# RWKV attention and a mixture of experts: the output projection as twelve products of rounded parts, the output bias added to x by DMA

## The chip, the cores and the metric

One core of one Trainium2 chip runs the whole kernel. The metric is device time in microseconds (us) of one execution. TensorE (PE) multiplies, VectorE (DVE), ScalarE (ACT) and GpSimd (POOL) work on tiles of 128 partitions, SyncE (SP) issues most DMAs.

## What is computed

x has the shape (4, 1024, 512). A layer of time mixing with a recurrence over time, then a layer of eight experts of which each token takes one, each followed by a layer norm:

```python
xk, xv, xr = (x_prev + (x - x_prev) * tm for tm in (tmk, tmv, tmr))
k, v, r = xk @ Wk.T + bk, xv @ Wv.T + bv, xr @ Wr.T + br
wkv = _wkv_scan(k, v, time_decay, time_first)      # a scan over time, per channel
out = (sigmoid(r) * wkv) @ Wo.T + bo
x = _layernorm(x + out)
idx = argmax(softmax(x @ wg)); gate = probs[idx]
x = _layernorm(x + gate * (x @ W[idx].T + b[idx]))
```

All is float32, and the errors allowed are too small for one product of rounded numbers.

## The kernel before

**Blocks.** The time-mixing half runs over 8 blocks of 512 tokens (4 batches, 2 halves), channels on the partitions, in 4 chunks (c) of 128 channels. Each engine has its own program, a `step(i)` written out by hand that `walk` calls for blocks 0 to 6; block 7 (`last`; block 6 is called `before`, block 5 `earlier`) is written out once more, interleaved with the routing. Per block, `project` makes K, V and R of each chunk in 12 products of 512 columns: the weights and the mixed x are each split into a rounded part (HI, type fp32r) and the rest (LO), and HI*HI, HI*LO and LO*HI are summed for four channel chunks. K, V and R have one PSUM bank each (kb, vb, rb), so `project(i, K, c+1)` waits until `distance(i, c)` on VectorE has read kb, V waits for `weigh_now` (evn_ready) and R for `denominator` (den_ready).

**VectorE in a step.** For each chunk it runs `recurrence` (two multiplications and two scans), `running_max` and `distance` of the next chunk, `cap_gate` and `denominator`. For each pair of chunks `try_guess`, `refine` and `result` turn a reciprocal guessed by ScalarE (`reciprocal_guess`, buffer `er`) into the result `rw`. Between them stand the mixing of the next block (`difference`, `mix_matrix`; mixing K waits for the last K product of this block, mixing R for the last R product) and the rows of the block before: `add_rows` adds the projected rows in PSUM to x, `bn_stats` and `bn_aggr` give mean and variance.

**Output projection.** `project_out(m, half, j)` makes 128 rows (j = 0 to 3) of block m during step m+1. Each tile is one bias product (ones times a split bias) and four products of whole float32 numbers, `rw` times `w_o`. Two PSUM banks (y_ps) are used in turn, so tile j+2 waits until VectorE has taken tile j (y_taken). Afterwards the rows are normed by ScalarE (`deviation`, `norm`), turned by TensorE and give router logits, and SP stores them to `x1_rows`.

**The last block.** Order on VectorE: result of the first pair, cap_gate(2), denominator(2), recurrence(3), one tile added, cap_gate(3), denominator(3), `try_guess`/`refine`/`result` of the second pair, then the sorting of the first 3072 tokens by expert (`early_columns` to `place_slots`), `expert_lo(0)`, `expert_lo(1)` and the ids of the rows to gather. TensorE runs project(R, 2), project_out(before, 0), project(R, 3), project_out(before, 1 to 3), the four tiles of the last block (`out_last`), then the turning of gathered rows. The expert weights are loaded and split meanwhile: `expert_hi(e)` on ScalarE (w_e_hi), `expert_lo(e)` on VectorE (w_e_lo). They go over buffers of the first half; `home(e)` gives experts 0 and 1 the places that come free first.

**Experts.** 39 tiles of 128 sorted rows, 17 of them full ones of one expert: gather by an indirect DMA, turn, split, 12 products, bias, norm, scatter. TensorE reads the place of the expert from `expert_full` and `slot_full`.

## Time and profile before

| | us |
|---|---|
| median of 3 runs | 641.59 |
| lowest, highest | 636.35, 644.02 |
| the profiled execution | 637.98 |
| its span, first to last instruction | 636.1 |
| mean granted TensorE clock | 0.974 of full |

Times below count from the start of the span. Steps 2 to 6 run from 134.11 to 401.76 (from the first instruction of recurrence(2, 0) to that of recurrence(7, 0)), the last block and the routing from there to about 482, the experts from 482 to the end. A row of a timeline has start, duration and, in brackets, the time that the engine sat idle before it and who ended it. TensorE instructions overlap, so a product is best costed from the start of one row to the start of the next.

### The profile page before, as it was taken

The page shows a single profiled execution, that of the slowest core. Times are in us where ns is not written, and L with a number is a line of the kernel's source. Part 1 is how long each engine was busy: PE and PEld are TensorE (multiplying, and loading weights), DVE is VectorE, ACT ScalarE, POOL GpSimd, SP SyncE. Part 2 cuts the span into 40 slices and gives each one's busy share as a digit, 9 for nine tenths or more (in the row PEclk, how much of TensorE's full clock was granted, in tenths as well). Part 3 has the DMA queues.
Part 4 walks back from the last instruction along what each step waited for, and adds up shares of the span by engine and source line. Part 5 has one row for each costly group of instructions (what it writes and reads, how often), then busy time and mean ns, then how long its engine had stood idle before and what let it go on. Part 6 is the DMA issues. An engine that isn't in the chain of part 4 may idle for free. (4 is left out here: it accounts for less than half of the span.)

```text
span 636.1 us, 8971 instructions
## 1 busy us (share of the span) xinstructions
PE 576.3 (91%) x2484; PEld 425.3 (67%) x2485; DVE 546.4 (86%) x875; ACT 409.4 (64%) x759; POOL 265.1 (42%) x209
## 2 busy tenths in 40 slices
PE   1687879999999999999999999999998999999991
PEld 1465656676767668767866876876466778777771
DVE  7978899998999999899899989878997789755671
ACT  5636465487665757647765674836958776876782
POOL 2154445443542443544255244421041565655541
PEclk9887989999999999999999999989989999999997
DMA  8130010031013104102110400617653786766650
GB/s 303 35 127 2 0 67 0 2 116 60 24 37 130 34 1 132 49 16 99 66 33 15 152 34 0 231 35 265 195 177 126 211 236 201 246 208 199 212 179 0
DMA packets 36566, 67.64 MB, mean 106 GB/s; under 512 B 8560, under 2 KB 8560, under 8 KB 36532
## 3 DMA queue, kind: packets, MB, share of 16 engines
q1 hardware_dynamic: 30292, 48.29, 23.1%
q0 software_dynamic: 6240, 18.94, 9.3%
q8 instruction: 16, 0.26, 0.2%
q14 instruction: 18, 0.15, 0.1%
HBM read 50.17 MB, written 18.88 MB: 109 GB/s over the span
## 5 line engine op out<-in xcount | busy, mean ns | idle before, releaser
L1108 POOL TENSOR_TENSOR mixed<-unsplit,mixed 128x1024 fp32r<-128x1024 f32 x44 | 106.7, 2445 | 149.7 <-ACT mixed L764 149.7
L512 PE MATMUL kb<-mixed,w_kvr 128*128 128x512 f32 x384 | 98.5, 407 | 21.6 <-DVE w_kvr L1450 13.8
L512 PE MATMUL vb<-mixed,w_kvr 128*128 128x512 f32 x384 | 102.6, 418 | 12.5 <-DVE evn L1282 12.5
L694 PE MATMUL y_ps<-w_e_hi,xgT 128*128 x312 | 108.3, 406 | 3.3 <-DVE yo L1745 2.4
L512 PE MATMUL rb<-mixed,w_kvr 128*128 128x512 f32 x384 | 100.7, 412 | 3.3 <-DVE ee L1296 3.3
L512 PEld LDWEIGHTS kb<-mixed,w_kvr 128*128 128x128 f32 x384 | 73.6, 195 | 40.6 <-issue 13.5
L530 PE MATMUL y_ps<-w_o,rw 128*128 128x512 f32 x224 | 100.6, 592 | 0.0
L512 PEld LDWEIGHTS vb<-mixed,w_kvr 128*128 128x128 f32 x384 | 74.1, 198 | 33.7 <-DVE evn L1282 15.7
L512 PEld LDWEIGHTS rb<-mixed,w_kvr 128*128 128x128 f32 x384 | 73.3, 193 | 25.1 <-issue 5.7
L1118 POOL TENSOR_TENSOR ee<-ee,state 128x512 f32<-128x512 f32 x32 | 35.0, 1094 | 108.8 <-DVE state L1266 108.1
L1233 DVE SCALAR_TENSOR_TENSOR unsplit<-diff,vec,xb 128x512 f32<-128x512 f32 x96 | 65.8, 746 | 8.0 <-PE kb L512 6.0
L694 PEld LDWEIGHTS y_ps<-w_e_hi,xgT 128*128 128x128 f32 x312 | 58.7, 188 | 18.4 <-issue 6.5
L530 PEld LDWEIGHTS y_ps<-w_o,rw 128*128 128x128 f32 x224 | 42.5, 190 | 42.5 <-issue 40.7
L764 ACT ACTIVATE mixed<-unsplit 128x1024 fp32r<-128x1024 f32 x48 | 50.6, 1054 | 17.5 <-DVE unsplit L1233 17.5
L694 PE MATMUL y_ps<-w_e_lo,xgT 128*128 x156 | 61.5, 394 | 0.0
L779 ACT ACTIVATE e<-state 128x512 f32<-128x512 f32 x32 | 20.2, 631 | 64.2 <-DVE state L1250 64.2
L1745 DVE SCALAR_TENSOR_TENSOR yo<-y_ps,xg,yo 128x512 f32<-128x512 f32 x39 | 29.2, 749 | 15.2 <-PE y_ps L694 12.8
L1070 ACT ACTIVATE yo<-yo,nmr,rstd 128x512 f32<-128x512 f32 x39 | 31.8, 816 | 15.9 <-DVE nmr L1752 8.2
L1243 DVE TENSOR_TENSOR_SCAN state<-kb,state,wdec 128x512 f32<-128x512 f32 x32 | 40.3, 1261 | 1.3 <-ACT state L805 1.3
L1266 DVE TENSOR_TENSOR_SCAN state<-eb,state,e 128x512 f32<-128x512 f32 x32 | 40.8, 1274 | 0.4 <-ACT state L814 0.4
L1273 DVE TENSOR_TENSOR_SCAN state<-eb,state,ev 128x512 f32<-128x512 f32 x32 | 40.3, 1258 | 0.0
L1120 POOL TENSOR_TENSOR evn<-evn,state 128x512 f32<-128x512 f32 x32 | 38.1, 1190 | 2.4
(238 smaller groups left out, 1016.7 us busy)
## 6 DMA issues: line engine op xcount, KB each, us to landing
bias<-b_experts SPq DMA_DIRECT2D x39, 256.0 KB
w_e_raw<-w_experts SPq DMA_DIRECT2D x8, 1024.0 KB, 7.9
rows<-x SPq DMA_DIRECT2D x28, 256.0 KB, 2.6
x_rows<-rows SPq DMA_DIRECT2D x28, 256.0 KB, 2.1
xb<-xT SPq DMA_DIRECT2D x4, 1026.0 KB, 5.5
xb<-xT SPq DMA_DIRECT2D x3, 1024.0 KB, 5.1
w_raw<-w_square SPq DMA_DIRECT2D x2, 1024.0 KB, 10.4
xb<-xT SPq DMA_DIRECT2D x2, 512.0 KB, 5.4
```

Of the source, the lines that this page charges most:

```text
L512: mm = pe.matmul(bank, w_kvr[m][:, a, h, o:o + P], mixed[m][:, bb, h, :], start=(k == 0), stop=(k == 3 * CH - 1))
L530: mm = pe.matmul(y_ps[:, j % 2, :], rw[:, half, c, j * P:(j + 1) * P], w_o[:, c, :], start=False, stop=(c == CH - 1))
L694: mm = pe.matmul(y_ps[:, n % 2, :], xgT[n % 3][:, a, c, :], w[:, bass.ds(p, 1), c, :].rearrange("p u o -> p (u o)"), start=(c == 0 and (a, ...
L764: act.activation(mixed[m][:, HI, 2 * hp:2 * hp + 2, :], unsplit[m][:, LO, 2 * hp:2 * hp + 2, :], ACT.Copy).then_inc(mixed_hi, 1)
L1070: act.activation(yo[n][:], yo[n][:], ACT.Identity, bias=nmr2[:, n:n + 1], scale=rstd2[:, n:n + 1]).then_inc(out_ready, 1)
L1108: pool.tensor_tensor(mixed[m][:, LO, 2 * hp:2 * hp + 2, :], unsplit[m][:, LO, 2 * hp:2 * hp + 2, :], mixed[m][:, HI, 2 * hp:2 * hp + 2, :] ...
L1118: pool.tensor_tensor(ee[:, p, b, :], ee[:, p, b, :], state[:, b, SB, 0:TB], ALU.add).then_inc(den_added, 1)
L1120: pool.tensor_tensor(evn[:, p, b, :], evn[:, p, b, :], state[:, b, SA, 0:TB], ALU.add).then_inc(num_added, 1)
L1233: ins = dve.scalar_tensor_tensor(out=unsplit[m][:, LO, h, :], in0=diff[:, h, :], scalar=vec[:, VEC_MK + m, h:h + 1], in1=xb[:, h, 0:TB], o ...
L1243: dve.tensor_tensor_scan(state[:, c % 2, SQ, 1:], kb[:], wdec[:, c:c + 1].to_broadcast([P, TB]), state[:, c % 2, SQ, 0:1], ALU.max, ALU.ad ...
L1266: dve.tensor_tensor_scan(state[:, c % 2, SB, 1:], eb[:], e2[:, c % 2], state[:, c % 2, SB, 0:1], ALU.mult, ALU.add).then_inc(b_scanned, 1)
L1273: dve.tensor_tensor_scan(state[:, c % 2, SA, 1:], eb[:], ev2[:], state[:, c % 2, SA, 0:1], ALU.mult, ALU.add).then_inc(a_scanned, 1)
```

## The change

- The output projection has 12 products of rounded parts for each tile, as K, V and R have, and no bias product. `result` writes over its reciprocal in `er`; ScalarE rounds it (`result_hi`), VectorE takes the rest (`result_lo`), which again writes over `er`. The buffers of the second pair are one set for both halves, so `reciprocal_guess(i, 1)` waits until all tiles of block i-1 are projected.
- In a step, `result_hi(m, 1)` stands on ScalarE after enter_ab(i, 1) and `result_lo(m, 1)` on VectorE after distance(i, 2), ahead of `difference`; `result_hi(i, 0)` after enter_ab(i, 3) and `result_lo(i, 0)` after distance(i+1, 0). w_o is split at the start (two copies on ScalarE ahead of the steps, two subtractions on VectorE in step 0); its LO part takes the free end of the place of xb, where the weights of expert 7 go later.
- The bias bo is added to x in DRAM: SP copies each block of x to `x_biased` (1 MB, DRAM to DRAM), GpSimd issues a DMA of bo, repeated over 512 rows, that accumulates on it, between leave(i, 0) and leave(i, 1), and SP loads the rows from there. The splitting of bo and its two DMAs go.
- Statistics: `add_rows` sums its output (accum_out), `average` makes the negative mean, and ScalarE makes the variance by a Square with accumulator for each tile; bn_stats and bn_aggr go.
- The last block: experts lie at their own index; 6 is loaded and split first (`expert_hi(6)` after gate_r(last, 2), `expert_lo(6)` before cap_gate(last, 2)), 0 and 1 after R is done, 4 and 5 only when all rows are projected, 7 is loaded only then. Two tiles of the last block are begun with the first pair's products (`out_first`, `out_second`). TensorE reads one index for each tile of experts in place of two.

The core of the diff:

```diff
--- before.py
+++ after.py
...
+        rw_hi_at = {(0, 0): first_at, (1, 0): rw_at, (0, 1): rw_at + 2 * pair, (1, 1): rw_at + 2 * pair}
+        rw_hi = {hp: place(f"rw_hi{hp[0]}{hp[1]}", [P, 2, TB], F32R, at=at) for hp, at in rw_hi_at.items() if hp != (1, 1)}
+        rw_lo = {hp: place(f"rw_lo{hp[0]}{hp[1]}", [P, 2, TB], F32R, at=at + pair) for hp, at in rw_hi_at.items() if hp != (1, 1)}
+        er = {hp: place(f"er{hp[0]}{hp[1]}", [P, 2, TB], F32, at=at + pair) for hp, at in rw_hi_at.items() if hp != (1, 1)}
+        for parts in (rw_hi, rw_lo, er):
+            parts[1, 1] = parts[0, 1]
...
+            def copy_block(n, half):
+                sp.dma_start(sum_block[n], x_block[n]).then_inc(x_copied[half], 16)
...
-            load_experts((0, 1))
+            load_experts((6,))
+            sp.wait_ge(x_summed[0], BATCH * 16)
             load_rows(last - 1, (0, 1))
             store_rows(last - 2, (2, 3))
             load_rows(last - 1, (2, 3))
             sp.wait_ge(k_filled, CHUNKS)
-            load_experts((2, 3))
+            load_experts((0, 1))
             sp.wait_ge(v_filled, CHUNKS)
-            load_experts((4, 5))
+            load_experts((2, 3, 4, 5))
...
             sp.wait_ge(num_added, CHUNKS)
+            sp.wait_ge(x_summed[1], BATCH * 16)
             for j in range(TPB):
-                sp.dma_start(rows_last[:, j], x_v[last * TPB + j]).then_inc(last_loaded, 16)
-            load_experts((6, 7))
+                sp.dma_start(rows_last[:, j], sum_v[last * TPB + j]).then_inc(last_loaded, 16)
             store_rows(last - 1, range(TPB))
+            sp.wait_ge(y_filled, TILES)
+            load_experts((7,))
...
-            def bias_out(bank):
-                pe.matmul(bank, ones[:], bo2[:], start=True, stop=False)
+            def out_pair(bank, half, p, j):
+
+                for c in range(2 * p, 2 * p + 2):
+                    hi, lo = (part[half, p][:, c % 2, j * P:(j + 1) * P] for part in (rw_hi, rw_lo))
+                    w_lo_c = w_o_lo[c // 3][:, c % 3, :]
+                    pe.matmul(bank, hi, w_o[:, c, :], start=(c == 0), stop=False)
+                    pe.matmul(bank, hi, w_lo_c, start=False, stop=False)
+                    mm = pe.matmul(bank, lo, w_o[:, c, :], start=False, stop=(c == CH - 1))
+                return mm
 
             def project_out(n, half, j):
 
...
-                bias_out(y_ps[:, j % 2, :])
-                for c in range(CH):
-                    mm = pe.matmul(y_ps[:, j % 2, :], rw[:, half, c, j * P:(j + 1) * P], w_o[:, c, :],
-                                   start=False, stop=(c == CH - 1))
+                for p in range(PAIRS):
+                    mm = out_pair(y_ps[:, j % 2, :], half, p, j)
                 mm.then_inc(y_filled, 1)
...
+            def out_first(j):
+
+                pe.wait_ge(wkv_done, last * 2 + 1)
                 if j == 0:
                     pe.wait_ge(den_ready, CHUNKS)
-                elif j == 1:
+                else:
                     pe.wait_ge(evn_ready, CHUNKS)
-                else:
-                    pe.wait_ge(y_taken, last * TPB + (j - 1))
-                bias_out(bank)
-                for c in range(CH):
-                    mm = pe.matmul(bank, rw[:, HALVES - 1, c, j * P:(j + 1) * P], w_o[:, c, :], start=False, stop=(c == CH - 1))
+                out_pair(last_banks[j], 1, 0, j)
+
+            def out_second(j):
+                pe.wait_ge(wkv_done, last * 2 + 2)
+                out_pair(last_banks[j], 1, 1, j).then_inc(y_filled, 1)
+
+            def out_last(j):
+                pe.wait_ge(wkv_done, last * 2 + 2)
+                pe.wait_ge(y_taken, last * TPB + (j - 1))
+                for p in range(PAIRS):
+                    mm = out_pair(last_banks[j], 1, p, j)
                 mm.then_inc(y_filled, 1)
...
-            out_last(0)
+            out_first(0)
+            out_first(1)
+            out_second(0)
             turn_rows(before, 0)
-            out_last(1)
+            out_second(1)
...
-            def reciprocal_guess(i, p):
+            def reciprocal_guess(i, half, p):
 
                 g = i * 2 + p
+                er_p = er[half, p]
+                if not isinstance(i, int) or i + p > 1:
+                    act.wait_ge(y_filled, (i + p - 1) * TPB)
                 act.wait_ge(den_ready, i * CH + (2 * p + 2))
-                act.activation(er[:, p], ee[:, p], ACT.Ln, scale=2.0 ** -LN_SHIFT).then_inc(den_ln, 1)
+                act.activation(er_p[:], ee[:, p], ACT.Ln, scale=2.0 ** -LN_SHIFT).then_inc(den_ln, 1)
...
+            def result_hi(i, half, p):
+
+                act.wait_ge(rw_raw, i * 2 + (p + 1))
+                act.activation(rw_hi[half, p][:], er[half, p][:], ACT.Copy).then_inc(rw_rounded, 1)
...
-                act.activation(rstd[:, two], stats[:, two, 1], ACT.Ln, bias=eps_t[:]).then_inc(var_ln, 1)
+                wait(act, logits_done, n * TPB)
+                for j in range(2 * h, 2 * h + 2):
+                    wait_apart(act, squares_done, n * TPB + j)
+                    act.activation(x1T[:].rearrange("p c q -> p (c q)"), rows[:, j], ACT.Square, bias=mean[:, j:j + 1],
+                                   accum_out=rstd[:, j:j + 1]).then_inc(squares_done, 1)
+                wait_apart(act, squares_done, n * TPB + (2 * h + 2))
+                act.activation(rstd[:, two], rstd[:, two], ACT.Ln, bias=eps_t[:], scale=1.0 / H).then_inc(var_ln, 1)
...
+            reciprocal_guess(last, 1, 0)
 
             act.wait_ge(k_filled, CHUNKS)
-            expert_hi(0)
             entry_weight(last, 3)
             decay(last, 3)
             weight(last, 3)
             enter_ab(last, 3, *here)
+            result_hi(last, 1, 0)
             gate_r(last, 2)
-            expert_hi(1)
+            expert_hi(6)
 
             gate_r(last, 3)
-            reciprocal_guess(last, 1)
+            reciprocal_guess(last, 1, 1)
             act.wait_ge(a_scanned, CHUNKS)
             deviation_before(0)
+            result_hi(last, 1, 1)
             norm(before, 0)
             act.wait_ge(r_filled, CHUNKS)
-            expert_hi(2)
-            expert_hi(3)
+            expert_hi(0)
+            expert_hi(1)
             deviation_before(1)
             norm(before, 1)
             move_turned(before, 0)
-            expert_hi(4)
-            expert_hi(5)
+            expert_hi(2)
+            expert_hi(3)
             move_turned(before, 1)
-            act.wait_ge(y_filled, last * TPB)
-            expert_hi(6)
             deviation_last(0)
             norm_last(0)
             move_turned(before, 2)
             move_turned(before, 3)
+            act.wait_ge(y_filled, TILES)
+            expert_hi(4)
             deviation_last(1)
             norm_last(1)
+            expert_hi(5)
...
+            def add_out_bias(n, batch, half):
+
+                wait_apart(pool, x_copied[half], batch * 16 + 16)
+                pool.dma_start(sum_block[n], bo[0:1, :].rearrange("u h -> (u h)").partition_broadcast(TB),
+                               accum_op=ALU.add).then_inc(x_summed[half], 16)
...
-                dve.scalar_tensor_tensor(out=rw[:, half, 2 * p:2 * p + 2, :], in0=evn[:, p], scalar=-1.0,
-                                         in1=er[:, p], op0=ALU.mult, op1=ALU.mult).then_inc(wkv_done, 1)
-
-            def add_rows(n, j, bank=None):
+                dve.scalar_tensor_tensor(out=er[half, p][:], in0=evn[:, p], scalar=-1.0,
+                                         in1=er[half, p][:], op0=ALU.mult, op1=ALU.mult).then_inc(rw_raw, 1)
+
+            def result_lo(i, half, p):
+
+                dve.wait_ge(rw_rounded, i * 2 + (p + 1))
+                dve.tensor_tensor(rw_lo[half, p][:], er[half, p][:], rw_hi[half, p][:].bitcast(F32), ALU.subtract).then_inc(wkv_done, 1)
...
+                dve.scalar_tensor_tensor(out=rows[:, j], in0=rows[:, j], scalar=1.0, in1=y_ps[:, j % 2, :],
+                                         op0=ALU.mult, op1=ALU.add, accum_out=row_sum[:, j:j + 1]).then_inc(y_taken, 1)
+
+            def average(n, h):
+                two = slice(2 * h, 2 * h + 2)
+                dve.wait_ge(y_taken, n * TPB + (2 * h + 4))
+                dve.tensor_tensor(mean[:, two], row_sum[:, two], share[:], ALU.mult).then_inc(stats_done, 2)
...
             result(last, 1, 0)
+            expert_lo(6)
             cap_gate(last, 2)
             denominator(last, 2)
 
             recurrence(last, 3)
-            add_before(0)
+            result_lo(last, 1, 0)
+            add_rows(before, 0)
             cap_gate(last, 3)
             early_counts_of_tiles()
             denominator(last, 3)
-            add_before(1)
-            average_before(0)
+            add_rows(before, 1)
+            average(before, 0)
             early_limits()
             gates(0, EARLY, gate_e, 1)
-            try_guess(last, 1)
-            refine(last, 1)
+            try_guess(last, 1, 1)
+            refine(last, 1, 1)
             result(last, 1, 1)
 
-            add_before(2)
+            add_rows(before, 2)
+            result_lo(last, 1, 1)
             early_columns()
-            add_before(3)
-            average_before(1)
+            add_rows(before, 3)
+            average(before, 1)
...
```

## Rows read from the trace of the kernel before

**Rows 1.** Stretches: us, PE, PEld, DVE, ACT, POOL busy (x), clock, DMA share, GB/s.
```profile
134.11:401.76 267.65, 264.69 (x1134) 192.79 (x1133) 252.53 (x328) 174.18 (x304) 117.96 (x71) 1.00 0.18 59
...
57.50:62.80 5.30, 5.28 (x12) 4.18 (x13) 5.26 (x5) 2.23 (x5) 3.34 (x3) 0.50 0.00 0
```
**Rows 2.** Waits of VectorE in steps 2 to 6: total us, times, longest.
```profile
DVE unsplit L1233 <- PE kb L512: 4.2, 5, 1.0
DVE rb L1289 <- ACT rb L771: 3.3, 5, 0.7
DVE rows L1326 <- PE y_ps L530: 2.0, 5, 0.7
DVE unsplit L1233 <- PE rb L512: 1.9, 5, 0.5
```
**Rows 3.** Timeline of TensorE in step 2: start us, us, [idle before <-releaser].
```profile
150.68 3.02 PE L512 MATMUL kb<-mixed,w_kvr 128*128 128x512 f32 x12 [1.07 <-DVE state L1250]
...
181.08 3.59 PE L530 MATMUL y_ps<-w_o,rw 128*128 128x512 f32 x8
184.11 3.32 PE L512 MATMUL vb<-mixed,w_kvr 128*128 128x512 f32 x12
187.26 2.88 PE L512 MATMUL kb<-mixed,w_kvr 128*128 128x512 f32 x12
189.99 2.89 PE L512 MATMUL vb<-mixed,w_kvr 128*128 128x512 f32 x12
```
**Rows 4.** Timeline of VectorE in step 2.
```profile
157.15 0.70 DVE L1289 TENSOR_SCALAR rb<-rb 128x512 f32<-128x512 f32 x1 [0.67 <-ACT rb L771]
...
171.57 1.28 DVE L1336 BATCH_NORM_STATS2 bn<-rows 128x6 f32<-128x512 f32 x2
172.77 0.42 DVE L1340 BATCH_NORM_AGGREGATE stats<-bn 128x2 f32<-128x6 f32 x2
173.10 0.67 DVE L1289 TENSOR_SCALAR rb<-rb 128x512 f32<-128x512 f32 x1
```
**Rows 5.** Groups by line, whole span: rest of a rounding, copy, square, expert_lo.
```profile
L1444 DVE TENSOR_TENSOR mixed<-unsplit,mixed 128x1024 fp32r<-128x1024 f32 x4 | 4.8, 1218 | 0.0
L764 ACT ACTIVATE mixed<-unsplit 128x1024 fp32r<-128x1024 f32 x48 | 50.6, 1054 | 17.5 <-DVE unsplit L1233 17.5
L1064 ACT ACTIVATE squares<-yo,mean 128x512 f32<-128x512 f32 x39 | 27.9, 716 | 3.0 <-DVE mean L1748 2.7 <-issue 0.3
L1562 DVE TENSOR_TENSOR w_e_lo<-w_e_raw,w_e_hi 128x2048 fp32r<-128x2048 f32 x8 | 17.9, 2284 | 0.0
```
**Rows 6.** Timeline of VectorE in the last block and the sorting.
```profile
435.50 1.23 DVE L1319 SCALAR_TENSOR_TENSOR rw<-evn,er 128x1024 f32<-128x1024 f32 x1
438.31 0.70 DVE L1289 TENSOR_SCALAR rb<-rb 128x512 f32<-128x512 f32 x1 [1.59 <-ACT rb L771]
...
452.36 0.68 DVE L1550 SCALAR_TENSOR_TENSOR rows<-rows,y_ps 128x512 f32<-128x512 f32 x1
...
467.61 0.17 DVE L1661 TENSOR_SCALAR ids_full<-lists_ps 128x17 uint32<-128x17 f32 x1
```
**Rows 7.** Timeline of ScalarE in the same stretch.
```profile
432.08 1.90 ACT L957 ACTIVATE w_e_hi<-w_e_raw 128x2048 fp32r<-128x2048 f32 x1
...
446.43 1.06 ACT L833 ACTIVATE er<-ee 128x1024 f32<-128x1024 f32 x1 [2.90 <-DVE ee L1296]
...
480.19 0.58 ACT L1060 ACTIVATE xgT<-kb 128x512 fp32r<-128x512 f32 x1
```
**Rows 8.** Timeline of TensorE in the same stretch.
```profile
439.80 3.03 PE L512 MATMUL rb<-mixed,w_kvr 128*128 128x512 f32 x12 [0.94 <-DVE ee L1296]
...
465.70 5.29 PE L640 MATMUL y_ps<-w_o,rw 128*128 128x512 f32 x8
...
476.58 0.64 PE L539 MATMUL t_ps<-ident,rows 128*128 128x128 f32 x4
```
**Rows 9.** Timeline of GpSimd in step 2: the gap between two of its chunks.
```profile
201.21 1.09 POOL L1118 TENSOR_TENSOR ee<-ee,state 128x512 f32<-128x512 f32 x1 [8.38 <-DVE state L1266]
```

205 lines of the change are left out of this document (94 added, 111 removed).

## Prediction

> **What bounds the kernel now.** I read the stretches first, then the waits of VectorE, then the timelines of a step and of the last block. In steps 2 to 6 TensorE is busy 264.7 of 267.7 us and VectorE 252.5 [rows 1]: 52.9 and 50.5 of a step of 53.5 us. Both are nearly full, so a gain on TensorE alone can bring little more than VectorE's idle time. That idle time is in four waits, 11.4 us in five steps, 2.3 a step [rows 2]. Two of them (mixing K on the last K product, cap_gate(1) on the gate of R; 7.5 us) lie in one short stretch: TensorE starts project(K, 3) when distance(2) is done, at 150.68, having itself waited 1.07 [rows 3], and cap_gate(1) starts at 157.15 [rows 4]. In these 6.5 us run two projections and a gate, and no tile of the output. The other two (rows on y_ps, mixing R on the last R; 3.9 us, 0.8 a step) come after three or four tiles of the output projection. From the last block on the chain is another: VectorE and ScalarE take turns up to the result of the second pair, VectorE sorts without a pause, and the ids of the rows to gather are out at 467.61 [rows 6].
>
> **The steps.** A tile of the output projection costs 3.03 us for its four float32 products (181.08 to 184.11), and the projection behind it takes 3.15 in place of 2.73 (184.11 to 187.26, and 187.26 to 189.99) [rows 3]; the bias product is one of twelve such, 0.23. The new tile is twelve rounded products, 2.73. It saves 3.03 + 0.42 + 0.23 - 2.73 = 0.95 us, 3.8 a step, and TensorE falls to 49.1.
>
> VectorE, a step: bn_stats and bn_aggr go, 1.53 us for two rows (171.57 to 173.10) [rows 4], 3.1 for four. Two small averages and four reads of accumulators come; the aggregates beside them (0.42 for two [rows 4]) are the nearest row, so between 0 and 1.2, I take 0.5. Two result_lo come at 1.2 us, as the same subtraction of the same size [rows 5], 2.4. So its work stays as it is: -3.1 + 0.5 + 2.4 = -0.2. What counts is where it lies. The result_lo of the second pair stands in the stretch of 6.5 us that TensorE and ScalarE set, and fills the wait there: it is free, and the two waits there shrink with it. If that cover were gone it would cost 1.2. The other result_lo is paid in full. The waits on y_ps and on R vanish, since TensorE comes to them three tiles, 2.9 us, earlier: -0.8. Step: -3.1 + 0.5 + 1.2 - 0.8 = -2.2. ScalarE gets four squares of 0.72 and two copies of 1.05 [rows 5], 5 to 6 us on 34.8 of 53.5 [rows 1]. Most lie in its idle time; two squares stand ahead of the rstd that `shift` waits for, 0.3 late. I take -1.9 a step, -9.5 for five. The bounds are -2.5 (every wait gone, and the work 0.2 less), -12.5 in all, and -1.0 (the free result_lo is paid after all), -5.
>
> Start, steps 0 and 1: step 1 loses the same work without the waits, -1.3; step 0 gets a result_lo and has no statistics, +1.2; the splitting of bo, an instruction of VectorE, goes, and that of w_o is work in waits: -0.7. Together -0.8.
>
> GpSimd issues a DMA between leave(i, 0) and leave(i, 1), where it idles 8.38 us [rows 9], and denominator(i, 1) needs leave(i, 1) only some 10 us later. No trace row shows an accumulating DMA; between nothing and 8.4 us it costs nothing, and I take nothing. SP's copy and wait for the sum stand behind load_x, with rows needed half a step later. The DMA share is 0.18 [rows 1]; with the copy (1 MB read and written) and the sum it may triple, still free.
>
> **The last block.** Four places, in order.
> (a) expert_lo(6) stands before cap_gate(2) and waits for expert_hi(6). On ScalarE that stands behind result_hi(last, 0), which waits for `result` to end at 436.7 [rows 6]: 436.7 + 1.05 (copy) + 0.6 (gate) + 1.9 (expert_hi [rows 7]) = 440.25. Then expert_lo, 2.25 [rows 5]: cap_gate(2) starts at 442.5, not 438.31 [rows 6]: +4.2. Queued behind it are denominator(2), so project(R, 3), and all of the chain.
> (b) result_lo(last, 0) lies before denominator(3): +1.2, with accumulators denominator(3) is 5.6 late, at 451.9.
> (c) reciprocal_guess(last, 1) now also waits until TensorE has projected the fourth tile of `before`, whose LO part it overwrites. TensorE was idle 6 us before project(R, 3), which starts at 443.9. After an idle time of 3.5 us it ran at half clock for 5.3 us [rows 1]; so this projection takes 4.3 to 5.3, not 2.9 [rows 8], and tiles 1, 2, 3 follow at 2.73 and end about 456.8. The guess starts there, not at 446.43 [rows 7]: +10.4. (At full clock only the bank sets it: tile 1 taken at 452.6, tile 3 done at 455.5.)
> (d) Behind `result`, at +10.4, ScalarE rounds (1.05) and VectorE subtracts (1.2), less 0.6 that the added row covers: early_columns and so the ids come 12.1 late, 479.7 for 467.61 [rows 6].
> (e) TensorE then has two tiles left; before, the first took 5.29 at a falling clock [rows 8], now 2.7 to 4.3, so the last turned rows come at 487.0 for 476.58, +10.4. ScalarE before needed 3.6 us from there to the first gathered tile (480.19 [rows 7]). Now expert_hi(4) and (5) stand between, 1.9 each: +3.8, +14.2 in all. The stretch from there on (three expert_lo, biases) has the same work, and experts are bound by TensorE. The load of expert 7, issued near 487, has until about 495; the deviation ahead of the last block adds 0.8, one index read less for each tile gives back 0.5 at most. I take +14.5; bounds +10 (full clock, 4 and 5 hidden) and +18.
>
> **Sum.** -9.5 - 0.8 + 14.5 = +4.2 us. The profiled execution took 637.98 us (span 636.1 and 1.9 around it), which becomes 642.2. Its time is 3.6 below the median 641.59, so the median after is 645.8, say 646. Within the bounds: -12.5 - 0.8 + 10 = -3.3 to -5 - 0.8 + 18 = +12.2, 638 to 654.
>
> **The rivals.**
> *The clock falls in the steps* (slower). TensorE gets idle time in each step: 53.5 - 1.9 - 49.1 = 2.5 us, at K 3, V 1 and V 2. If one such gap takes the clock to half for the two projections behind K 3, as after 3.5 us idle (0.50 [rows 1]), the stretch of 6.5 us grows by 1.5 to 4.8 us, paid by VectorE: +7.5 to +24 in five steps, 654 to 670. It decides from +0.4 us a step. Against: after 1.07 us idle the projection took 3.02 at clock 1.00 [rows 1, 3]; I expect no gap over 1.5. The Trainium skill, "TensorE: Matmul & The Clock Gate", section on oscillation, says that idle gaps between bursts of products throttle the engine again each time; the trace agrees only for its long gaps.
> *The end is covered* (faster). If ScalarE's and VectorE's order lets (c) and (e) overlap with work that was late anyway, the end costs only (a), (b) and the result's split, +6; with the waits of the steps all gone the change is -7, 634.5. It decides where the end costs under 4. Against: VectorE runs from 452.36 to 467.61 without an idle bracket [rows 6], there is no slack to eat.
> *The DMA on GpSimd is dear* (slower). If issuing takes over 16 us, leave(i, 1) holds up denominator(i, 1), each us above it seven times; 20 us would be +28, 674. For it: nothing in the trace bounds it. Against: the cover of 8.4 us and more.
> The Trainium skill, "SBUF — State Buffer", section "Who interferes with whom", says that a VectorE instruction with two SBUF inputs shuts out a GpSimd one that reads SBUF; result_lo is such an instruction. By that rule GpSimd loses 2.4 us a step more, of 53.5 in which it is busy 23.6 [rows 1]: the sum would be the same. No row here tells the two apart.
> *The end is worse than summed* (expert 7 late, low clock in more tiles): +8 more, 654.
>
> **Chances.** Forecast 0.50, clock 0.14, covered end 0.15, DMA 0.06, worse end 0.15. The range holds forecast, covered end and the near side of the two slower ones: 634 to 656. A measurement of this kernel can tell about 1%, 6.4 us, from no change. Faster by more needs the covered end: 0.13. Slower by more (above 648) takes the slow rivals and the upper tail of the forecast: 0.37. Same: 0.50.
>
> **What would show it.** A step of 51.6 us, VectorE busy 50, its waits on y_ps and R at zero, result_lo ahead of `difference` without adding to the 6.5 us; if the step is above 53, the clock column tells of the clock, a late denominator(1) of GpSimd. cap_gate(2) of the last block behind expert_lo(6) and 4.2 later, the guess released by y_ps, the ids 12 later counted from recurrence(7, 0), the first expert product 14 later. I am wrong if the stretch from recurrence(7, 0) to the first expert product (401.76 to 482) grows by under 10 us, or if five steps save less than 5 or more than 13.

## The result, and the profile after

The changed kernel takes 651.66 us (median of 10 runs, 650.75 to 655.88), the kernel before 639.74 on the same chip (10 runs, 635.0 to 644.47): a ratio of 1.0199, 95% interval 1.016 to 1.0239. It is slower by 12 us; 646.0 was forecast, with 634 to 656 as the range. The forecast was a growth of 4.2 us, so the measured one is nearly three times as large.

Its profiled execution has a span of 651.3 us against 636.1. Of these 15.2 us some 3 belong to the two executions and not to the change: the one before lies 1.8 us under its median, the one after (653.06 us) 1.4 above. Where the 15.2 us are, cut at the first instruction of recurrence(2, 0), of recurrence(7, 0) and at the first expert product:

| stretch | before | after | difference | forecast |
|---|---|---|---|---|
| start, steps 0 and 1 | 134.11 | 132.74 | -1.4 | -0.8 |
| steps 2 to 6 | 267.65 | 262.27 | -5.4 | -9.5 |
| recurrence(7, 0) to first expert product | 80.59 | 100.70 | +20.1 | +14.5 |
| experts | 153.75 | 155.6 | +1.8 | 0 |

The stretches after, with the columns of [rows 1] (length, busy time of each engine with its instructions, granted clock, DMA share, GB/s): steps 2 to 6, then project(last, R, 3), then list_full.

```profile
132.74:395.01 262.27, 250.12 (x1200) 204.67 (x1200) 256.26 (x328) 197.51 (x353) 121.68 (x76) 1.00 0.38 101
439.25:444.52 5.27, 5.27 (x13) 4.21 (x14) 5.27 (x7) 0.00 (x0) 2.65 (x2) 0.54 0.47 173
...
471.12:476.11 4.99, 4.99 (x28) 4.99 (x27) 4.63 (x4) 2.66 (x3) 0.00 (x0) 0.53 0.02 3
```

In the steps TensorE is busy 250.1 us where it was 264.7, VectorE 256.3 where it was 252.5: the two have changed places, and VectorE is now the busier one. The clock stayed at 1.00 there. In the last block it fell to about half again and again. The waits of VectorE in the five steps (total, times, longest) that answer to [rows 2]:

```profile
DVE rb L1342 <- ACT rb L796: 1.8, 5, 0.4
DVE nmr L1398 <- ACT rstd L881: 0.7, 4, 0.2
```

Of 11.4 us of waits 2.5 are left. But its work did not stay as it was: from the timeline of step 2, the two averages on VectorE, and what GpSimd ran beside them (each of its two entries with x2 is a pair of subtractions of 2.4 us):

```profile
170.67 0.97 DVE L1393 TENSOR_TENSOR mean<-row_sum,share 128x2 f32<-128x2 f32 x1
...
184.74 0.57 DVE L1393 TENSOR_TENSOR mean<-row_sum,share 128x2 f32<-128x2 f32 x1
```

```profile
169.20 4.80 POOL L1153 TENSOR_TENSOR mixed<-unsplit,mixed 128x1024 fp32r<-128x1024 f32 x2 [6.78 <-ACT mixed L789]
...
182.87 4.77 POOL L1153 TENSOR_TENSOR mixed<-unsplit,mixed 128x1024 fp32r<-128x1024 f32 x2 [4.84 <-ACT mixed L789]
```

An instruction of two columns takes 0.97 and 0.57 us. Both times it ends where the first subtraction of the pair must end (169.20 + 2.4 = 171.6; 182.87 + 2.4 = 185.3). In the last block, where GpSimd stood idle, the same instruction took 0.16 us (at 448.32 and 464.61).

The last block on VectorE, to be read with [rows 6]; the bracket is the idle time before the row:

```profile
400.68 0.16 DVE L1398 TENSOR_TENSOR nmr<-mean,rstd 128x2 f32<-128x2 f32 x1 [1.90 <-ACT rstd L881]
...
435.57 2.29 DVE L1599 TENSOR_TENSOR w_e_lo<-w_e_raw,w_e_hi 128x2048 fp32r<-128x2048 f32 x1 [3.50 <-ACT w_e_hi L1000]
437.78 0.69 DVE L1342 TENSOR_SCALAR rb<-rb 128x512 f32<-128x512 f32 x1
...
446.93 0.69 DVE L1349 SCALAR_TENSOR_TENSOR ee<-rb,ee 128x512 f32<-128x512 f32 x1
...
455.18 1.23 DVE L1356 TENSOR_TENSOR ee<-ee,er 128x1024 f32<-128x1024 f32 x1 [5.41 <-ACT er L863]
...
476.31 0.17 DVE L1704 TENSOR_SCALAR ids_full<-lists_ps 128x17 uint32<-128x17 f32 x1
...
494.13 0.69 DVE L1771 TENSOR_TENSOR xgT<-kb,xgT 128x512 fp32r<-128x512 f32 x1 [10.67 <-ACT xgT L1106]
```

On ScalarE, with [rows 7]: the guess, the two expert_hi ahead of the first gathered tile, and that tile:

```profile
452.91 1.06 ACT L861 ACTIVATE er<-ee 128x1024 f32<-128x1024 f32 x1 [7.68 <-PE y_ps L537]
...
487.48 1.90 ACT L1000 ACTIVATE w_e_hi<-w_e_raw 128x2048 fp32r<-128x2048 f32 x1
...
491.73 1.89 ACT L1000 ACTIVATE w_e_hi<-w_e_raw 128x2048 fp32r<-128x2048 f32 x1
493.52 0.57 ACT L1106 ACTIVATE xgT<-kb 128x512 fp32r<-128x512 f32 x1
```

And on TensorE, with [rows 8]: logits and project(last, R, 0) at the start of the block, project(last, R, 3), the second half of the first split tile, logits(before, 0) with its wait, list_full, the first expert product.

```profile
401.28 1.06 PE L564 MATMUL lists_ps<-wgs,x1T 128*128 128x8 f32 x8 [1.80 <-ACT x1T L891]
...
402.58 4.58 PE L525 MATMUL rb<-mixed,w_kvr 128*128 128x512 f32 x12
...
439.25 5.27 PE L525 MATMUL rb<-mixed,w_kvr 128*128 128x512 f32 x12 [7.33 <-DVE ee L1349]
...
461.33 0.80 PE L535 MATMUL rb<-w_o,rw_hi 128*128 128x512 f32 x1 [5.67 <-DVE rw_lo L1376]
...
469.84 1.03 PE L564 MATMUL eb<-wgs,x1T 128*128 128x8 f32 x8 [3.53 <-ACT x1T L891]
...
471.12 4.99 PE L686 MATMUL lists_ps<-place_k,place_early 128*128 128x32 f32 x24
...
495.71 0.78 PE L717 MATMUL y_ps<-w_e_hi,xgT 128*128 x1
```

Places (a), (c) and (e) of the prediction are these waits: 3.50 us for expert_hi(6), a guess that TensorE's y_ps releases after 7.68 us of idle time, 10.67 us for the gathered tile. Behind its gaps TensorE came back at about half clock: project(R, 3) behind 7.33 us took 5.27 for 3.03 [rows 8], list_full behind 3.53 (a wait for x1T just ahead of it) 4.99 for 2.83. The profile gives a granted clock of 0.61 for the 4.4 us of project(R, 0), 0.50 for the half tile at 461.33 and 0.50 for out_last(2), at 475.95.

### The profile page after: what moved, and what is told of

The parts are those of the page before. It is cut to its first block and busy times, and to the rows that moved or that the text cites. A ratio compares the mean times of both kernels' runs of the same rounds, so it can differ in the third digit from the quotient of the medians.

```text
span 651.3 us, 9262 instructions
## 1 busy us (share of the span) xinstructions
PE 557.2 (86%) x2580; PEld 449.4 (69%) x2581; DVE 556.3 (85%) x874; ACT 443.8 (68%) x824; POOL 274.5 (42%) x217
## 5 line engine op out<-in xcount | busy, mean ns | idle before, releaser
L525 PE MATMUL vb<-mixed,w_kvr 128*128 128x512 f32 x384 | 99.7, 410 | 19.8 <-DVE evn L1335 19.8
L525 PE MATMUL rb<-mixed,w_kvr 128*128 128x512 f32 x384 | 98.0, 406 | 10.2 <-DVE ee L1349 9.9
L717 PEld LDWEIGHTS y_ps<-w_e_hi,xgT 128*128 128x128 f32 x312 | 59.4, 190 | 16.5 <-issue 4.0
L789 ACT ACTIVATE mixed<-unsplit 128x1024 fp32r<-128x1024 f32 x48 | 50.7, 1056 | 13.2 <-DVE unsplit L1286 12.4
L535 PE MATMUL y_ps<-w_o,rw_hi 128*128 128x512 f32 x120 | 49.4, 411 | 0.0
L536 PE MATMUL y_ps<-w_o_lo,rw_hi 128*128 128x512 f32 x120 | 48.3, 403 | 0.0
L537 PE MATMUL y_ps<-w_o,rw_lo 128*128 128x512 f32 x120 | 48.1, 401 | 0.0
L1234 POOL DMA_INDIRECT xg<-x_rows,ids_full x17 | 18.8, 1107 | 56.7 <-DVE ids_full L1704 31.6
L1171 POOL TENSOR_TENSOR evn<-evn,state 128x512 f32<-128x512 f32 x32 | 40.6, 1268 | 1.9
## 6 DMA issues: line engine op xcount, KB each, us to landing
w_raw<-w_square SPq DMA_DIRECT2D x2, 1024.0 KB, 10.4
```

Source lines behind the costliest of these rows:

```text
L525: mm = pe.matmul(bank, w_kvr[m][:, a, h, o:o + P], mixed[m][:, bb, h, :], start=(k == 0), stop=(k == 3 * CH - 1))
L535: pe.matmul(bank, hi, w_o[:, c, :], start=(c == 0), stop=False)
L536: pe.matmul(bank, hi, w_lo_c, start=False, stop=False)
L537: mm = pe.matmul(bank, lo, w_o[:, c, :], start=False, stop=(c == CH - 1))
L717: mm = pe.matmul(y_ps[:, n % 2, :], xgT[n % 3][:, a, c, :], w[:, bass.ds(p, 1), c, :].rearrange("p u o -> p (u o)"), start=(c == 0 and (a, ...
L789: act.activation(mixed[m][:, HI, 2 * hp:2 * hp + 2, :], unsplit[m][:, LO, 2 * hp:2 * hp + 2, :], ACT.Copy).then_inc(mixed_hi, 1)
```

## The experiments

Two numbers of each run's profile are followed: the mean of steps 3 to 6 (step 2 came out at 52.5 in some profiles and at 53.4 in others of kernels whose steps are the same, so it is left out), and the stretch from recurrence(7, 0) to the first expert product. The stretch is good to about half a us: in the five kernels with the last block of the changed one (after, e1, e8, e11 and, but for a moved shift, e6) it is 100.2 to 101.2. Each comes from one profiled execution. Ratios are to the kernel before on the same chip.

| kernel | us | ratio, 95% interval | steps 3 to 6 | stretch |
|---|---|---|---|---|
| before | 639.74 | 1 | 53.47 | 80.6 |
| after | 651.66 | 1.0199 (1.016 to 1.0239) | 52.45 | 100.7 |
| e1 average of one input | 653.74 | 1.0198 (1.0137 to 1.0259) | 52.45 | 100.5 |
| e8 average by column | 650.69 | 1.0183 (1.0136 to 1.0229) | 52.14 | 101.2 |
| e11 no bias at all | 652.45 | 1.0189 (1.0133 to 1.0246) | 52.44 | 100.2 |
| e12 float32 products | 648.79 | 1.0154 (1.01 to 1.0208) | 52.26 | 98.0 |
| e14 before + sums | 636.67 | 0.9962 (0.993 to 0.9995) | 53.25 | 80.3 |
| e15 before + bias by DMA | 634.98 | 0.9918 (0.9884 to 0.9952) | 52.52 | 83.0 |
| e13 before + both | 633.09 | 0.9898 (0.9849 to 0.9947) | 52.29 | 80.3 |
| e2 expert_lo(6) late | 647.45 | 1.0095 (1.0059 to 1.0132) | 52.44 | 95.4 |
| e3 own place of the last pair | 648.48 | 1.0125 (1.0063 to 1.0186) | 52.44 | 94.9 |
| e4 expert_hi(4), (5) late | 651.89 | 1.0169 (1.0105 to 1.0232) | 52.45 | 97.0 |
| e5 second tile before R, 3 | 652.94 | 1.0204 (1.016 to 1.0248) | 52.45 | 100.5 |
| e6 shift late | 651.34 | 1.0181 (1.0138 to 1.0223) | 52.45 | 100.8 |
| e7 e2 to e6 and e8 | 642.79 | 1.0057 (1.0033 to 1.0081) | 52.14 | 90.5 |
| e9 e7, R, 0 before the logits | 642.40 | 1.006 (1.0024 to 1.0095) | 52.09 | 90.0 |
| e10 e9, last tiles before the lists | 642.75 | 1.0049 (1.0022 to 1.0076) | 52.18 | 89.5 |
| e16 float32 products, orders of e7 | 643.24 | 1.0055 (1.0027 to 1.0082) | 52.26 | 87.9 |

### The steps: which part gains

**The average (e1, e8).** My theory from the rows above was the one the prediction had cited a page for: two inputs from SBUF against a running GpSimd instruction. e1 takes one input away:

```diff
-                dve.tensor_tensor(mean[:, two], row_sum[:, two], share[:], ALU.mult).then_inc(stats_done, 2)
+                dve.tensor_scalar(mean[:, two], row_sum[:, two], -1.0 / H, None, ALU.mult).then_inc(stats_done, 2)
```

> The changed kernel with one line different: average multiplies row_sum by the constant -1/H (one tensor input) instead of by the tensor share (two tensor inputs). In the changed kernel the two averages of a step took 0.96 and about 0.55 us, in the last block 0.16. Theory A (the two-input form waits for GpSimd's running subtraction): both take 0.16 here too, a step is 1.1 to 1.2 us shorter, five steps 5.5 to 6 us less than 262.27, the whole 5 to 7 us less. Theory B (the average waits for the accumulator's read just ahead of it, whatever its form): the averages stay at 0.5 to 1 us and the time stays as it is. Theory C (the time is real but covered): the averages shrink and the waits behind them grow by as much, nothing gained.

The same two rows of step 2 in the timeline of e1:

```profile
170.56 0.98 DVE L1393 TENSOR_SCALAR mean<-row_sum 128x2 f32<-128x2 f32 x1
...
184.63 0.57 DVE L1393 TENSOR_SCALAR mean<-row_sum 128x2 f32<-128x2 f32 x1
```

Nothing changed: theory A in this form fell. e8 makes the average one column at a time, two instructions of 128x1 with one input:

```diff
+                for j in range(2 * h, 2 * h + 2):
+                    dve.tensor_scalar(mean[:, j:j + 1], row_sum[:, j:j + 1], -1.0 / H, None, ALU.mult).then_inc(stats_done, 1)
```

> The changed kernel with each average of two columns made as two instructions of one column each, 128x1. With one tensor input or two, the average of two columns took 0.98 and 0.56 us, and ended both times when the running subtraction of GpSimd must have ended (start of its pair plus half of 4.8). Theory A (the instruction of two columns takes both of VectorE's port pairs, which GpSimd holds; one column can't be read in halves): four instructions of 0.16 in a step, 0.9 us less a step, 4 to 5.5 us in all. Theory B (any instruction of VectorE that reads and writes SBUF alone, after an accumulator's read, waits for GpSimd): the first of the two columns still takes 0.5 to 1.0, nothing gained or 0.3 us a step lost.

Its group by line (instructions, busy time, mean ns of one, idle time before):

```profile
L1394 DVE TENSOR_SCALAR mean<-row_sum 128x1 f32<-128x1 f32 x22 | 2.3, 145 | 0.2
```

And in step 2, with GpSimd's pair of subtractions running from 169.52 to 174.31 us:

```profile
170.91 0.21 DVE L1394 TENSOR_SCALAR mean<-row_sum 128x1 f32<-128x1 f32 x2
```

145 ns each, with GpSimd working as before. So it was neither the accumulator ahead of it nor "any SBUF instruction", but a form. The Trainium skill, "SBUF — State Buffer", section "Who interferes with whom", has both halves of it: a VectorE instruction with two SBUF inputs shares a port pair with GpSimd, and a `tensor_scalar` in a mode that uses both ports takes the same pair, so that the later of the two blocks until the other ends. The Trainium skill, "VectorE: DVE Perf Modes", section "Mode 2×_2P", says that this mode reads a tensor in two halves, one through each port; that a single column can't be halved, and so stays out of the mode, is my conclusion from it. The three kernels agree (0.97, 0.98 and 0.145 us), but no run here shows the mode itself. VectorE's work shrank by 1.0 us a step (256.3 to 251.2 in five), the step by 0.31. VectorE's waits in the five steps grew from 2.5 to 6.4 us: for the gate of R from 1.8 to 3.2, for rstd behind ScalarE's squares from 0.7 to 2.5, for project(K) from nothing to 0.7. TensorE waits too (10.2 us, 4.7 of them for x1T from ScalarE). So in this kernel no engine is the bound alone: VectorE, ScalarE and TensorE wait for one another. Theory A in kind, a third of its size; the whole moved by less than the intervals can tell.

**The transfers (e11).** The copies, the sum and its issue on GpSimd taken out, the rows loaded from x.

```diff
-                add_out_bias(i, s.batch, s.half)
-                    copy_block(i + 1, 1 - s.half)
-        sum_v = x_biased.rearrange("(n p) h -> n p h", p=P)
+        sum_v = x.rearrange("b (n p) h -> (b n) p h", p=P)
```

> The changed kernel without adding bo at all: no copy of x, no accumulating DMA on GpSimd, the rows are loaded from x itself. It leaves a part of the computation out, so its time is only a measure of what the transfers cost. Theory A (as forecast, the copy, the sum and their issue on GpSimd lie under other work): the same time within 0.3%, the steps the same to 0.1 us. Theory B (the 16 MB more of traffic, or GpSimd's issue of 1.00 us a step, hold something up): 2 to 7 us less.

```profile
135.05:397.31 262.26, 250.15 (x1200) 204.69 (x1200) 256.27 (x329) 197.45 (x353) 116.86 (x71) 1.00 0.18 61
```

The DMA share falls from 0.38 to 0.18, the five steps from 262.27 to 262.26. In the steps the transfers are free, as forecast.

**The products (e12).** Rounding undone: four float32 products of `er` and w_o, no result_hi, no result_lo, no split of w_o.

```diff
-                    pe.matmul(bank, hi, w_o[:, c, :], start=(c == 0), stop=False)
-                    pe.matmul(bank, hi, w_lo_c, start=False, stop=False)
-                    mm = pe.matmul(bank, lo, w_o[:, c, :], start=False, stop=(c == CH - 1))
+                    mm = pe.matmul(bank, er[half, p][:, c % 2, j * P:(j + 1) * P], w_o[:, c, :], start=(c == 0), stop=(c == CH - 1))
```

> The changed kernel with the rounded products undone: the result stays one float32 matrix over the reciprocals, four float32 products a tile, no result_hi, no result_lo, no splitting of w_o; bias by DMA, accumulators and the order of the end stay. Theory A (the rounded products win in the steps and lose in the last block, as forecast): a step is as long or up to 0.6 us longer than the changed kernel's 52.5, TensorE busy 52.0 of it; the stretch from recurrence(7, 0) to the first expert product is 4 to 6 us shorter than 100.6 (result_hi and result_lo gone twice). The whole 647 to 651. Theory B (the split costs more on VectorE than it saves on TensorE everywhere): steps of 51.5, the whole 640 to 644.

```profile
132.90:394.52 261.62, 259.73 (x1113) 188.85 (x1112) 249.05 (x319) 189.01 (x343) 122.07 (x77) 1.00 0.38 101
```

TensorE is at 259.7 of 261.6, VectorE at 249.1, and a step is 0.19 us *shorter* than with the twelve products. The whole is where theory A had it, but not for its reason: the rounding wins nothing in the steps, and the stretch of the last block is 2.7 us shorter without it. Of these 2.7 us, 2.0 are there at cap_gate(0) already (10.9 us behind recurrence(7, 0) for 12.9), where project(R, 0) ran at full clock in e12 (2.84 us to the next product) and not in the changed kernel (4.42).

**The other two parts, on the kernel before (e13, e14, e15).** With them the question is which of sums and bias made the 1.0 us a step.

```diff
-                dve.bn_stats(bn[:, j, :], rows[:, j]).then_inc(bn_done, 1)
+                dve.scalar_tensor_tensor(out=rows[:, j], in0=rows[:, j], scalar=1.0, in1=y_ps[:, j % 2, :],
+                                         op0=ALU.mult, op1=ALU.add, accum_out=row_sum[:, j:j + 1]).then_inc(y_taken, 1)
```

```diff
-                bias_out(y_ps[:, j % 2, :])
+                add_out_bias(i, s.batch, s.half)
```

The first is in e14, the second in e15, both in e13.

> The kernel before with two parts of the change alone: the rows' sums by accumulators with the average by column and the squares on ScalarE, and bo added to x by DMA. The output projection stays four float32 products from the place of its own, the order of the last block is that of the kernel before. Theory A (the steps' gain is these two parts', and the last block's loss is that of the shared places and the order they force): steps of 51.5 to 52.3 instead of 53.5, 262 down to 258 to 261 for five, the stretch from recurrence(7, 0) to the first expert product within 3 us of 80.6, and the whole 628 to 634, faster than before by 1 to 2%. Theory B (a part of the last block's loss comes with the squares that ScalarE does ahead of it, or with the rows that wait for the sum): the stretch grows by 5 or more and the whole is at 636 to 641.

> The kernel before with the sums by accumulators, the average by column and the squares on ScalarE alone; bo stays a product. Theory A (VectorE bounds the steps and bn_stats with bn_aggr took 3.06 us of it): 1.2 to 1.8 us less a step, the whole 629 to 635. Theory B (TensorE, 52.9 busy of 53.5, is the bound as soon as VectorE is relieved): 0.3 to 0.6 us less a step, the whole 634 to 638.

> The kernel before with bo added to x by DMA alone, four products of 0.23 us a step gone from TensorE, statistics and projection as before. Theory A (TensorE is bound only in part of a step): 0.2 to 0.5 us less a step, the whole 636 to 639. Theory B (VectorE is the bound): no change within 0.3%.

Steps 2 to 6 of the three, in the order e14, e15, e13:

```profile
132.50:399.76 267.26, 266.01 (x1141) 194.18 (x1140) 240.82 (x328) 191.05 (x346) 118.70 (x72) 1.00 0.18 59
```

```profile
134.12:396.75 262.63, 259.14 (x1111) 188.45 (x1110) 251.53 (x327) 172.64 (x303) 121.39 (x76) 1.00 0.38 100
```

```profile
130.21:393.31 263.10, 261.42 (x1121) 190.46 (x1120) 240.91 (x329) 190.55 (x347) 123.64 (x77) 1.00 0.38 100
```

e14 takes 11.7 us of work off VectorE in five steps (252.5 to 240.8), and a step is 0.22 us shorter; TensorE stays at 266.0 of 267.3: theory B, and less than it said. e15 takes four products of 0.23 us a step off TensorE and a step is 0.95 us shorter, as much as the products themselves and twice theory A. In e13 TensorE is busy 208.9 us of the 209.2 of steps 3 to 6, without a wait. In the kernel before, TensorE was nearly the only bound; its idle time of 2.3 us a step was not a measure of what it gave back. e13 has both, steps of 52.29 and a stretch of 80.3, as its theory A (the five steps, 263.1, are above its 258 to 261, since step 2 took 53.9): it is faster than the kernel before by 1.0% (0.5 to 1.5). It has the lowest median of the kernels here, but its interval overlaps that of e15.

### The last block: what the 20 us are

e13 also separates here. Sums, squares and the biased rows are in it, and its stretch is 80.3. e12 has the same and float32 products too, but the shared places and the order of the experts of the change: 98.0. So 17.7 of the 20 us belong to the places and to the order that they force, 2.7 to the rounding or, as said above, in the greater part to the clock of project(R, 0).

**(a) expert_lo(6) late (e2).**

```diff
             result(last, 1, 0)
-            expert_lo(6)
             cap_gate(last, 2)
...
             gates(0, EARLY, gate_e, 1)
+            expert_lo(6)
```

> The changed kernel with expert_lo(6) moved on VectorE from before cap_gate(last, 2) to behind gates(0), where VectorE waited 5.41 us for the guess. Theory A (place (a) of the prediction is a wait of the chain): cap_gate(2) of the last block starts 4.1 us earlier counted from recurrence(7, 0) (42.77 becomes about 38.7), project(R, 3) starts after 3 us idle instead of 7.3, expert_lo(6) disappears in the wait for the guess, and the first expert product comes 4 to 6 us earlier (98.5 becomes 93 to 95), the whole is 4 to 6 us faster. Theory B (the chain behind it waits for something else, so the wait only moves): cap_gate(2) is earlier but the guess is released as late as before, under 1 us gained.

```profile
434.23 0.70 DVE L1342 TENSOR_SCALAR rb<-rb 128x512 f32<-128x512 f32 x1 [1.67 <-ACT rb L796]
...
473.53 0.17 DVE L1704 TENSOR_SCALAR ids_full<-lists_ps 128x17 uint32<-128x17 f32 x1
```

cap_gate(2) starts 37.2 us behind recurrence(7, 0) (397.05) instead of 42.8, the ids come 76.5 behind it instead of 81.3, the stretch is 5.3 shorter. Theory A, but not all of it is this edit's. In e2 TensorE came to the start of the last block as in the changed kernel, with the same order there and the same wait, and yet ran project(R, 0) at full clock:

```profile
403.31 1.06 PE L564 MATMUL lists_ps<-wgs,x1T 128*128 128x8 f32 x8 [1.80 <-ACT x1T L891]
...
404.62 2.99 PE L525 MATMUL rb<-mixed,w_kvr 128*128 128x512 f32 x12
```

So cap_gate(0), which stands ahead of the edit, is already 1.5 us earlier (11.3 behind recurrence(7, 0) for 12.9). The same happened in e3 (11.3), and in none of e1, e4, e5, e6, e7, e8 and e11. What decides it was not found. Of the 5.6 us at cap_gate(2), 4.0 are the edit's; of the 5.3 of the stretch, some 3.7, if the 1.5 lasts to its end.

**(c) A place of its own for the last pair (e3).**

```diff
+        own_at = base + 7 * mat + half_mat
+        rw_hi[2, 1] = place("rw_hi21", [P, 2, TB], F32R, at=own_at)
-            reciprocal_guess(last, 1, 1)
+            reciprocal_guess(last, 2, 1)
```

> The changed kernel, in which the last block's second pair (reciprocals, result and its two parts) lies in a place of its own, the LO half of w_k that is read no more, so that reciprocal_guess(last, 1) needs no fourth tile of the block before. Theory A (place (c)): the guess starts when denominator(3) is done, 447.7 instead of 452.9, the result's LO part 5 us earlier, TensorE has no 5.7 us gap before the second half of its tile and so stays at full clock in list_full (2.8 us instead of 5.0) and in the next tile (2.7 instead of 5.3): ids 5 to 7 us earlier and the whole 5 to 10 us faster. Theory B (VectorE's own order holds the result: the rows of the block before must be added first): the guess is early, the result is not, under 2 us gained.

```profile
447.68 1.06 ACT L865 ACTIVATE er<-ee 128x1024 f32<-128x1024 f32 x1 [2.44 <-DVE ee L1353]
```

```profile
464.62 1.85 PE L568 MATMUL eb<-wgs,x1T 128*128 128x8 f32 x8 [5.03 <-ACT x1T L895]
...
467.06 5.28 PE L690 MATMUL lists_ps<-place_k,place_early 128*128 128x32 f32 x24
```

The guess is released by denominator(3) and the stretch is 5.9 shorter, some 4.3 without the 1.5 us that came ahead of the edit, as in e2: theory A, if less than its 5 to 10. But its second half failed: list_full did not come back to 2.8 us. Now TensorE waits 5.03 us for x1T instead, and the list takes 5.28.

**(e) expert_hi(4) and (5) late (e4).**

```diff
-            act.wait_ge(y_filled, TILES)
-            expert_hi(4)
             deviation_last(1)
             norm_last(1)
-            expert_hi(5)
...
             move_gathered(1, 1)
+            act.wait_ge(y_filled, TILES)
+            expert_hi(4)
+            expert_hi(5)
```

> The changed kernel with expert_hi(4) and expert_hi(5) on ScalarE moved from before move_gathered(0) to behind move_gathered(1), and on VectorE expert_lo(4) behind split_gathered(1). Theory A (place (e)): move_gathered(0) starts 3.8 us earlier, VectorE's wait of 10.67 us falls to about 7, the first expert product comes 3.8 us earlier (98.5 becomes 94.7) and the whole is 3 to 4 us faster. Theory B (the experts' parts are late next: TensorE then waits for expert_lo(4), (5) or (7) in its first tiles): the first product is 3.8 earlier, and the stretch behind it is longer by as much.

```profile
492.02 0.69 DVE L1771 TENSOR_TENSOR xgT<-kb,xgT 128x512 fp32r<-128x512 f32 x1 [7.05 <-ACT xgT L1103]
```

The wait fell from 10.67 to 7.05, the stretch by 3.7, as in theory A; but the time moved by less than the intervals tell. From the first product on the experts took 156.8 us, 155.6 in the changed kernel; that is no sign of theory B, since e1, which changes nothing there, has 156.5.

**TensorE's gap (e5) and the squares (e6).** e5 projects tile 1 ahead of project(last, R, 3), e6 puts shift(earlier, 1) behind distance(last, 1).

```diff
+            project_out(before, 0, 1)
             project(last, R, 3)
-            for j in range(1, TPB):
+            for j in range(2, TPB):
```

```diff
-            shift(earlier, 1)
             running_max(last, 1)
             distance(last, 1)
+            shift(earlier, 1)
```

> The changed kernel with one thing moved on TensorE: the second tile of the block before is projected ahead of project(last, R, 3) instead of behind it. In the changed kernel TensorE idled 7.33 us there and then ran R, 3 in 5.27 us. Theory A (the gap and the half clock behind it are part of place (c)): the gap falls to 4.6 us, tiles 2 and 3 end 2.7 us earlier, the guess of the last pair starts 2.7 us earlier, 5 if R, 3 also takes 2.9 instead of 5.3; the first expert product (98.5 to 100.7 us behind recurrence(7, 0)) comes 3 to 5 earlier, and the whole is 3 to 5 us faster. Theory B (denominator(3) sets the guess as soon as the tiles are earlier): the guess gains under 2 us.

> The changed kernel with shift(earlier, 1) of the last block behind running_max and distance, as in the steps, instead of ahead of them, where it waited 1.80 us for the rstd behind two squares. Theory A: the wait falls to at most 0.3, everything behind it in the last block comes 1.5 to 2 us earlier, the whole is 1.5 to 2 us faster. Theory B (ScalarE, which is behind by its squares, is late with the entry weights too, and TensorE with the logits): under 0.5.

e5's project(R, 3) and the guess:

```profile
441.14 5.17 PE L525 MATMUL rb<-mixed,w_kvr 128*128 128x512 f32 x12 [4.55 <-DVE ee L1350]
```

```profile
453.20 1.06 ACT L862 ACTIVATE er<-ee 128x1024 f32<-128x1024 f32 x1 [6.19 <-PE y_ps L537]
```

The gap is 4.55 us as expected, but the clock is low behind it all the same (5.17 us), and the tiles then wait for rows to be taken (0.33 and 0.50). The guess is 1.6 us earlier (56.3 behind recurrence(7, 0) for 57.9), and that is given back at list_full. Theory B. e6 gained nothing either: VectorE comes to cap_gate(0) earlier and waits there.

```profile
407.98 0.70 DVE L1342 TENSOR_SCALAR rb<-rb 128x512 f32<-128x512 f32 x1 [3.40 <-ACT rb L796]
```

Before the shift was moved it waited 1.90 for rstd and then 1.5 for the gate; now 3.40 for the gate. What sets the gate is TensorE: logits(earlier, 0) waits 1.80 us for x1T and project(R, 0) behind it runs 4.58 (the rows of the changed kernel above). The same two in e13, where ScalarE has the same squares:

```profile
399.05 0.95 PE L548 MATMUL lists_ps<-wgs,x1T 128*128 128x8 f32 x8
...
400.25 3.01 PE L518 MATMUL rb<-mixed,w_kvr 128*128 128x512 f32 x12
```

No wait, 3.01 us. The squares are no cause by themselves: where TensorE is the bound it reaches the logits late enough, where it has been relieved it comes early and stands. Whether it then loses its clock is open: in e2 and e3 it stood as long (1.80 and 1.75) and kept it.

**All together (e7), and on (e9, e10).**

> All of it together on the changed kernel: average by column, expert_lo(6) late, a place of its own for the last pair, expert_hi(4) and (5) behind the gathered tiles, the second tile ahead of project(last, R, 3), shift(earlier, 1) late. Alone, in the stretch from recurrence(7, 0) to the first expert product (100.6 us), expert_lo(6) late gave 5.3, the own place 5.9, the two experts 3.7. Theory A (the places lie one behind the other, and add): the stretch falls by 15 to 18, to 83 to 86, against 80.6 in the kernel before; the steps lose 4 to 5 us more; the whole comes out at 632 to 637, faster than before by 0.5 to 1.5%. Theory B (VectorE's own work becomes the bound of the stretch: result_lo twice, expert_lo(6)): the stretch falls by 10 to 12 and the whole is at 638 to 642, no faster than before.

Alone, (a), (c) and (e) gave 5.3 + 5.9 + 3.7 = 14.9; together 10.2. Most of the gap is the clock of project(R, 0), full in e2 and e3 and low in e7 (4.59 us): without it the three give 3.7 + 4.3 + 3.7 = 11.7, so they nearly add. The stretch is as theory B had it and the whole a little above its 642, but not for its reason, since VectorE still idles 6.85 us before the gathered tile. On TensorE:

```profile
460.41 1.84 PE L568 MATMUL eb<-wgs,x1T 128*128 128x8 f32 x8 [3.43 <-ACT x1T L896]
...
462.86 5.28 PE L691 MATMUL lists_ps<-place_k,place_early 128*128 128x32 f32 x24
```

list_full is late because its turn comes behind logits(before, 0), which waits for ScalarE, and it runs at half clock. The ids are 75.0 behind recurrence(7, 0), in the kernel before 65.85; of these 9.1 us VectorE's wait for list_full is 1.90, and 3.6 are there at the guess.

> The kernel with all the orders together (642.8 us), and in its last block TensorE's project(last, R, 0) moved ahead of logits(earlier, 0), and on ScalarE gate_r(last, 0) ahead of move_turned(earlier, 1). There logits(earlier, 0) waited 2.12 us for x1T, which ScalarE fills only after the two squares of deviation(earlier, 1), R, 0 then ran in 4.59 us, and cap_gate(0) on VectorE waited 3.41. Theory A (the squares ahead of the last block cost by way of TensorE's queue): the wait of 3.41 falls under 0.5, and everything behind, to the first expert product (90.5 us behind recurrence(7, 0)), comes 2.5 to 3.5 earlier; the whole 2.5 to 3.5 less. Theory B (the logits that VectorE chooses from are then late instead, at 416.66): the gain is under 1.

cap_gate(0)'s wait of 3.41 was gone in e9, and VectorE waited 3.08 for project(K, 2) in its place; the stretch is 0.5 us shorter, no more than it varies by. Theory B in kind, though it was K 2 and not the logits that was late.

> The kernel before this one in the list, and in its last block the last two tiles of the output are projected ahead of list_full (TensorE waited 3.43 us there for x1T, ran list_full in 5.28 and the next tile in 5.3 at half clock), their rows are added behind the ids, expert_hi(4) and (5) lie in ScalarE's wait of 5.93 us, and the LO parts of experts 3, 4, 5 and 7 come among the first expert tiles. Theory A (the order of the end, and not the amount of work, keeps the change slow): the last turned rows come 6 to 10 us earlier, and so the first expert product; the whole is at 628 to 634, faster than the kernel before by 1 to 2%. Theory B (the load of expert 7, the gather and the biases on the queues are late next, or the experts' stretch is longer by what was moved into it): 636 to 640, no faster than before.

The stretch is 0.5 shorter, and the experts' part was 162.4 us in the profiled execution (155.9 in e7; this execution, 647.18, is 4.4 above its median), with TensorE waiting 3.5 us for bank y_ps and 4.7 for gathered rows. Neither order of the end brought the changed kernel below the one before: 642.4 and 642.75.

**Float32 products with the orders of e7 (e16).**

> The changed kernel with float32 products and all the orders together: average by column, expert_lo(6) late, a place of its own for the last pair, expert_hi(4) and (5) behind the gathered tiles, the second tile ahead of project(last, R, 3), shift(earlier, 1) late; result_hi and result_lo are gone. With the rounded products these orders brought the stretch from recurrence(7, 0) to the first expert product from 100.7 to 90.5 us; with float32 products and the old orders it was 98.0, in the kernel before 80.6, and with sums and DMA on the kernel before 80.3. Theory A (the 17 us left with float32 products are the waits of the shared places and of the order of the experts): the stretch falls to 83 to 87 and the whole to 636 to 640. Theory B (they come with the lower clock of TensorE after its gaps, whatever ends them): it stays above 92 and the whole above 643.

98.0 becomes 87.9, between the two theories. The orders give 10.1, as with the rounded products; 7.5 us remain over e13. The whole, 643.24, is above theory A's 636 to 640: it gained 5.6 us on e12 and not 10, and in the profiles the experts' part is 159.9 us for 154.8. Of these 5.1 us, 3.1 are a wait of TensorE for x1T_last, which e12 does not have. Two rows of TensorE show where a part is:

```profile
457.78 1.85 PE L564 MATMUL eb<-wgs,x1T 128*128 128x8 f32 x8 [4.84 <-ACT x1T L892]
...
460.23 5.28 PE L687 MATMUL lists_ps<-place_k,place_early 128*128 128x32 f32 x24
```

4.84 us of waiting for x1T, and a list at half clock (5.28 for the 2.83 of the kernel before). How the rest divides between expert_lo(6), which is 2.2 us more ahead of the ids, and the late rows was not told apart.

## Why the prediction was right and wrong

**Start, steps 0 and 1**: -1.4 for -0.8, near enough.

**The steps**: -5.4 for -9.5, close to the lower bound (-5). The step that failed is the first of the working: "VectorE, a step". I took what VectorE saves, and its waits that vanish, as what the step saves. The sum has three parts. Waits: 2.3 a step became 0.5, for 0.6 by the working (0.3, and 0.3 for the late rstd); right. Work: -0.2 was forecast; it grew by 0.75 (252.5 to 256.3 in five). The mis-sized term is "two small averages and four reads of accumulators", taken as 0.5 with bounds 0 and 1.2: the reads cost nothing (two adds start 0.61 us apart), the averages 0.97 + 0.57 = 1.54, outside of the bounds. I had the clash with GpSimd in the text, tied it to result_lo and let GpSimd be the loser; the result_lo of the steps fell in GpSimd's idle time (149.4 and 178.5, where its rows have gaps) and it was the smallest instruction that waited. With 1.0 us more the forecast step of 51.6 is 52.6; 52.45 was measured. That this comes out so well is in part luck, since e8 takes the term away again, VectorE's work is then 50.2 as forecast, and the step is 52.14 and not 51.6. The term accounts for 0.3 of the 0.85 us that the step is over the forecast; the other half us is waits that I had as vanished: in e8 1.3 us a step for the gate of R, rstd and project(K).

The accounting itself was wrong too, in a way that the sum hides. "Both are nearly full, so a gain on TensorE alone can bring little more than VectorE's idle time" is true, but what followed from it is not what I did. e14 and e15 show that TensorE was nearly the only bound: 0.9 us less on TensorE gave 0.95, 2.3 less on VectorE 0.22. The four tiles' 3.8 us on TensorE are two parts that I had put in one number: 0.9 of bias, which are nearly the whole gain of the steps, and 2.9 of rounding. The 3.8 were too much as well: TensorE's busy time fell by 2.9 a step (52.9 to 50.0, forecast 49.1), of which the undoing of the rounding in e12 gives back 1.9. For those VectorE, at 51.3 of 52.5, and the waits among the three engines take TensorE's place. The twelve products make the step 0.19 us longer (e12 to the changed kernel), or 0.15 shorter where the average goes by column (e13 to e8).

**The bias by DMA**: right at nothing (e11).

**The last block**: +20.1 for +14.5, above its upper bound of +18; the signs of being wrong named only a lower one for this stretch. The places were the right ones; the runs e2, e3 and e4 give (a), (c) and (e) some 3.7, 4.3 and 3.7 us. By its own terms, each counted from recurrence(7, 0); the measured values of (b) to (e) contain the first row's 2.1, the forecasts do not contain its 0.8:

| place | forecast | measured | what was missed |
|---|---|---|---|
| deviation ahead | +0.8 | +2.1 | TensorE idles 1.80, then R, 0 in 4.58 |
| (a) cap_gate(2) | +4.2 | +4.1 (+6.2 with the row above) | - |
| (b) denominator(3) | +5.6 | +8.0 | gate of R, 3 late by 0.65 |
| (c) guess | +10.4 | +13.2 | R, 3 in 5.27, the upper end |
| (d) ids | +12.1 | +15.5 | 0.43 of waiting for list_full; the rest is (c)'s |
| (e) first expert product | +14.2 | +20.1 | last turned rows +16.5 for +10.4: list_full 4.99 for 2.83, out_last(2) 5.3 for the 2.7 to 4.3 I had; expert_hi(4), (5) cost 3.6, as forecast |

The step that failed here is the price of TensorE's clock: the chain of waits was right and the clock was under-priced. I priced it for one projection; it came at R, 0, at R, 3, at the second halves of the two split tiles (behind 5.67 us), at list_full, at out_last(2) and at the first expert product. That is the rival "the end is worse than summed" by its second half, low clock in more tiles. Its first half did not happen: expert_hi(7) ran at once. What I had read of the clock was too simple as well. "The trace agrees only for its long gaps" is wrong: the trace of the kernel before has a low clock behind a short one, in project(last, R, 1), granted 0.63:

```profile
421.27 1.20 PE L547 MATMUL lists_ps<-wgs,x1T 128*128 128x8 f32 x8 [1.51 <-ACT x1T L852]
422.33 4.45 PE L512 MATMUL rb<-mixed,w_kvr 128*128 128x512 f32 x12
```

The changed kernel ran the same product at full clock behind 1.52 us, and project(R, 0) at the low one behind 1.80. Behind gaps of 1.5 to 2 us the clock was low in some executions and full in others.

**The rivals.** The clock in the steps stayed at 1.00: it didn't fall, though TensorE's longest wait there, for V, was 2.4 us and I had expected none over 1.5. The end was not covered: VectorE's waits in it grew to 3.50, 5.41 and 10.67. The DMA was not dear. The median, 651.66, lies in the range, and slower by more than 1%, the outcome, had 0.37 beside 0.50 for no change. The sum of the misses: +4.1 in the steps, +5.6 in the last block, +1.8 among the experts, -0.6 at the start. The 1.8 have no cause shown: the first product runs at a low clock (4.27 us), but the experts' part is 153.8 to 156.8 us in the kernels up to e9 and in e11 to e15, whose expert tiles are the same or nearly so.

## What to carry to other kernels

When two engines look full, ask which one the other waits for, and take the gains on that one only; a part that relieved the bound engine at the other's expense ended here at nothing. The cheap part of a bundle may be the one that pays: here one bias product of 0.23 us a tile gave nearly the whole gain of the steps, and the places that had to be shared for the twelve products, with the order that they forced, cost 18 us in the last block. Before you credit an edit with a gain, look at the rows ahead of it: e2 and e3 had 1.5 us that no edit had made. Price a new wait on TensorE with the half clock behind it, and again at each place downstream.

## What the runs showed of the hardware

- An instruction of VectorE on 128x2 elements took 0.97 and 0.57 us beside a running GpSimd subtraction, with two inputs or with one, 0.16 where GpSimd stood idle, and 0.145 on 128x1 beside the same subtraction.
- A copy of 1 MB in DRAM and an accumulating DMA of a repeated row onto it, once a step (DMA share 0.18 to 0.38), changed the step by 0.01 us. The issue of the accumulating one took GpSimd 1.00 us.
- After idle times of 7.33, 4.55 and 5.03 us TensorE ran its next instructions at about half clock, 5.27, 5.17 and 5.28 us (the 5.28 behind some small products); behind 1.80 us and some small products project(R, 0) took 4.58 in the changed kernel and 2.99 in e2, at granted clocks of 0.61 and 1.00.
